# Alternating column halves in a kernel of two attention layers and two expert layers

## What was changed

In the weighted sums the two inner loops change places, so that consecutive matmuls write to alternate halves of the partitions. In both routers each matmul of 128 tokens becomes two of 64, one for each half, with the same moving operand.

```diff
                 for half in range(2):
                     pe.wait_ge(t_evac, 4 * i + 2 * u + half + 1)
-                    for b in range(2):
-                        for j in range(4 * half, 4 * half + 4):
+                    for j in range(4 * half, 4 * half + 4):
+                        for b in range(2):
                             rows = slice(b * S, (b + 1) * S)
                             last = pe.matmul(ps_o[rows, 144 * u + 18 * j:144 * u + 18 * j + 18], prT[:, u, j, rows],
                                              vx[:, g, 2 * u + b, j, :, :].rearrange("p e c -> p (e c)"), start=True, stop=True)
...
                     for v in range(2):
-                        last = pe.matmul(l_ps[:, v * E:(v + 1) * E], xnT2[:, v * P:(v + 1) * P], wr[:, :], start=True, stop=True)
+                        for half in range(2):
+                            tokens = slice(half * S, (half + 1) * S)
+                            last = pe.matmul(l_ps[tokens, v * E:(v + 1) * E], xnT2[:, v * P + half * S:v * P + (half + 1) * S], wr[:, :],
+                                             start=True, stop=True)
...
                 for u in range(4):
-                    last = pe.matmul(ps_l[:, u * E:(u + 1) * E], xnT[:, a % RING, u * P:(u + 1) * P], wr[:, :], start=True, stop=True)
+                    for half in range(2):
+                        tokens = slice(half * S, (half + 1) * S)
+                        last = pe.matmul(ps_l[tokens, u * E:(u + 1) * E], xnT[:, a % RING, u * P + half * S:u * P + (half + 1) * S], wr[:, :],
+                                         start=True, stop=True)
```

## The computation

```python
x = x + L0_xattn(layernorm(x), ctx, ctx, padding)   # 16 heads of 8, causal inside a sequence
x = x + L0_ffn(layernorm(x))                        # 16 experts, top 2 of a softmax router
x = x + L1_xattn(layernorm(x), ctx, mask)           # 2 heads of 64
x = x + L1_ffn(layernorm(x))                        # 8 experts, top 1, and a shared gated expert
# in layer 0's attention:
prob = softmax(corr)
hidden = einsum('bhqk,bhkd->bhqd', prob, vh)        # the weighted sums
# routers:
logits = xt @ Wr + br                               # layer 0, 16 columns
logits = x_ @ router.T                              # layer 1, 8 columns
```

## Where the time went without the edit

| | |
|---|---|
| time, median of 3 | 999.54 us |
| span of the profiled execution | 999.9 us |
| TensorE matmuls busy (PE) | 824.1 us, 82% |
| TensorE weight loads busy (PEld) | 691.2 us, 69% |
| VectorE busy (DVE) | 666.2 us, 67% |
| ScalarE busy (ACT) | 577.6 us, 58% |
| GpSimd busy (POOL) | 510.4 us, 51% |
| weighted sums, L626 | 2048 records, 82.6 us busy, 41.6 to 341.9 us of the span |
| layer 0 router, L679 | 128 records, 18.1 us busy |
| layer 1 router, L1437 | 128 records, 749.7 to 821.4 us of the span |

### Profiler output for the unedited kernel

The page is one execution under the profiler, slowest core; times in us unless marked ns, Lnnn a source line. Parts: engine busy times, 40 slices in busy tenths (PEclk is TensorE's granted clock), DMA queues, the critical chain, the costliest instruction groups (busy, mean ns, idle before and its releaser), DMA issues. The chain is left out here.

```text
span 999.9 us, 27967 instructions
## 1 busy us (share of the span) xinstructions
PE 824.1 (82%) x9234; PEld 691.2 (69%) x9234; DVE 666.2 (67%) x2294; ACT 577.6 (58%) x1339; POOL 510.4 (51%) x612
## 2 busy tenths in 40 slices
PE   2799999999999612999996278888859998959997
PEld 1588777777877512999995155555538887849996
DVE  6788999999899651444455389998953556425554
ACT  2688888888887401666665277777755551213332
POOL 4011155555663764444444777777200644726777
PEclk9799999999999855999999599999987999979999
DMA  6000011111118223344433233333122213244441
GB/s 213 12 18 13 19 44 40 47 42 45 48 45 252 76 64 89 127 131 132 136 121 90 65 84 82 80 82 78 43 68 87 91 66 114 107 142 138 144 122 55
DMA packets 67572, 86.33 MB, mean 86 GB/s; under 512 B 22000, under 2 KB 50037, under 8 KB 66960
## 3 DMA queue, kind: packets, MB, share of 16 engines
q1 hardware_dynamic: 47728, 44.71, 15.2%
q0 software_dynamic: 17152, 39.36, 12.1%
q10 hardware_dynamic: 2592, 0.95, 0.4%
HBM read 50.47 MB, written 35.01 MB: 85 GB/s over the span
## 5 line engine op out<-in xcount | busy, mean ns | idle before, releaser
L1163 POOL DMA_INDIRECT f_rows_in<-f_xn_all,f_pos_i x128 | 125.9, 984 | 68.8 <-DVE a_mx L394 34.7
L766 POOL DMA_INDIRECT a_got<-f_rows_out,f_pos_i x128 | 122.7, 959 | 41.5 <-issue 35.7
L1163 POOL DMA_INDIRECT f_rows_in<-f1r_xn_all,f_pos_i x64 | 61.4, 960 | 73.2 <-DVEq L1230 33.6
L1560 POOL DMA_INDIRECT out<-f1e_y,f1e_ids x72 | 76.4, 1062 | 41.4 <-DVE f1e_y L1619 24.7
L1568 POOL DMA_DIRECT2D f_rows_out<-f0e_y x80 | 43.7, 546 | 87.9 <-DVE f0e_y L1622 71.0
L1672 ACT ACTIVATE f0e_hT<-f0e_ps_h,f0e_w 128x256 f32<-128x256 f32 (+1 forms) x160 | 63.7, 449 | 38.7 <-PE f0e_ps_h L1702 38.7
L1622 DVE TENSOR_TENSOR f0e_y<-f0e_ps_y,f0e_w 128x256 f32<-128x256 f32 (+1 forms) x80 | 31.8, 397 | 80.3 <-PE f0e_ps_y L1712 80.1
L626 PE MATMUL a_ps_o<-vx,a_prT 128*64 128x18 f32 x2048 | 82.6, 215 | 2.0 <-DVE x_sb L424 2.0
L626 PEld LDWEIGHTS a_ps_o<-vx,a_prT 128*64 128x64 f32 x2048 | 78.7, 138 | 7.7 <-issue 4.5
L394 DVE TENSOR_REDUCE a_mx<-a_ps_s 128x16 f32<-128x1024 f32 x64 | 77.8, 1216 | 5.3 <-PE a_ps_s L597 5.2
L298 POOL TENSOR_TENSOR x_sb<-x_sb,bo 128x256 f32<-128x256 f32 x32 | 23.2, 726 | 112.9 <-DVE a_xn L359 112.8
(11 more groups left out here) (300 smaller groups left out, 2052.5 us busy)
## 6 DMA issues: line engine op xcount, KB each, us to landing
f1e_x<-f_rows_in SPq DMA_DIRECT2D x32, 272.0 KB, 2.8
f0e_x<-f_rows_in SPq DMA_DIRECT2D x64, 128.0 KB, 2.0
f_rows_out<-f0e_y POOLq DMA_DIRECT2D x64, 128.0 KB, 2.0
f_w<-in_f_w SPq DMA_DIRECT2D x16, 257.0 KB
x_sb<-in_x SPq DMA_DIRECT2D x4, 1024.0 KB, 6.2
ctxT<-in_ctxT SPq DMA_DIRECT2D x32, 128.0 KB, 2.1
a_ctxT<-in_ctxT SPq DMA_DIRECT2D x32, 128.0 KB
f_w<-in_f_w SPq DMA_DIRECT2D x8, 384.0 KB, 6.4
```

The source lines that it names most:

```text
L766: pool.indirect_dma_start(got[:, n, k, :], None, N.rows_out[0:N.most, :], bass.IndirectOffsetOnAxis(ap=N.pos_i[:, k, t:t + 1], axis=0)).th ...
L1163: pool.indirect_dma_start(N.rows_in, bass.IndirectOffsetOnAxis(ap=N.pos_i[:, k, t:t + 1], axis=0), self.xn_all[:, t, :], None).then_inc(se ...
L1560: pool.indirect_dma_start(rows_of_out, bass.IndirectOffsetOnAxis(ap=ids[:, n, u:u + 1], axis=0), y[:, n, u, :], None, bounds_check=B * S - ...
```

## Forecast, written ahead of the run

TensorE was taken to set the pace in layer 0's attention and the layer 1 router stage. Counting 6 to 7 us in layer 0 and 4 us in layer 1, together 10 to 11 us, 999.5 becomes about 989 us, range 982 to 997.

## Timing with the edit

About level: a run takes 0.39% less time than it did.

The changed kernel takes 997.24 us (median of 20 runs) beside 1000.32 us for the kernel before in the same comparisons: a ratio of 0.9961 with a 95% interval of 0.9949 to 0.9973. By this ratio it is 3.9 us faster (the two medians lie 3.1 us apart), where 10 to 11 us were forecast. Single runs of the changed kernel spread from 992.6 to 1000.5 us, and the profiled one, 993.31 us with a span of 991.4 us, is among the quickest; so the 8.5 us between the two spans overstate the gain, and the traces are compared stage by stage.

A forecast was written before the change was run, and what follows sets the result against it.

The forecast's parts named there:

- 12 us of relief: Layer 0: TensorE would be relieved of some 12 us by the alternated weighted sums and the split router.
- 6 to 7 us for layer 0: Layer 0: of some 12 us of TensorE relief, about 6 to 7 us were counted as gain for the kernel.
- Closer spacing of the sums: Weighted sums, layer 0: alternating halves takes 4 to 5 ns off each of 2048 records, 8 to 10 us of TensorE time.
- VectorE is close behind, at 91%: Layer 0 attention: VectorE busy 36.31 of 40 us and unchanged handovers with TensorE let only 6 to 7 us count.
- The layer 0 router saves 4 us of TensorE time: Layer 0 router: as many records as layer 1's, the same saving less some overlap with neighbours, an estimated 4 us.
- The layer 1 router saves 4.5 to 5 us of TensorE time, 4 us at the end: Layer 1 router: two 64-column records at 60 to 68 ns replace one at 101 ns, 128 times; VectorE has room.

## Looking back

### Why the prediction was wrong

The direction was right and the size was not: 10 to 11 us forecast, 3.9 us measured. **The main cause is that the time saved in the weighted sums ran into ScalarE's copies of the keys in the ordinary passes of layer 0.** A pass is the work on one group of two tiles, and it is ordinary where no matmuls of the expert ranking stand between the sums. The value projections behind the sums may not start before ScalarE's last copy of the pass is done. They started 2.26 us after the first sum before the change and 2.26 us after it, and TensorE got a new wait of 4.6 us in 21 places for that copy. With one copy fewer and a cheaper maximum on VectorE, the same alternation gained 12.9 us (993.25 to 980.35 us); without these reliefs it gained 4.2 us. The second cause is the layer 0 router: it was to bring 4 of the 12 us of relief from which the 6 to 7 us for layer 0 were counted, and split alone it made the kernel 1.3 us slower. Sums and router together thus bring 2.9 us, and over 28 passes the trace of the whole change shows 2.7 us (268.3 to 265.6 us).

- *Closer spacing of the sums, 4 to 5 ns on each of 2048 records, 8 to 10 us of TensorE time.* Right in kind and somewhat small: the starts of the 64 records of a pass went from 36 to 29 ns apart, 0.41 us in each of 32 passes, 13 us in all. The forecast had taken 34 ns from the first 61 weight loads alone.
- *"VectorE is close behind, at 91%, and the handovers between the two stay", so 6 to 7 of 12 us get through.* This is the step that failed; the layer 0 router, next, is the second. A mean busy share of VectorE stood in for the question which wait ends last behind the sums. That wait was for ScalarE, and it was already nearly as late as the sums: its copies ended at 213.63 us, the last sum started at 213.76 us. So in ordinary passes nothing got through (9.26 us before, 9.25 us with the alternated sums alone), and the gain came from the seven passes in which ranking matmuls lengthen the stretch, about 0.6 us each, 4.2 us. VectorE was second in line, not first: with the copy left out alone, the alternation gained 5.3 us; with the maximum shortened alone, 4.5 us; with both, 12.9 us. Relief of either by itself says that it is not the limit, and only the pair shows that both are.
- *The layer 0 router saves 4 us of TensorE time.* This step failed too, and in sign. Split alone, it gave a ratio of 1.0013 (0.9999 to 1.0027), an ordinary pass of layer 0 grew from 9.26 to 9.35 us, and the stretch from the transposes before the router to the projection behind it from 1.38 to 1.44 us. I had priced a narrow record by its spacing in a long row of narrow ones, 30 to 34 ns. The spacing held (28 ns), but the router's eight records stand between 128-column matmuls, and going in and coming out cost 0.1 us each, more than the narrow loads save. Without this split the kernel takes 992.41 us, 8.1 us under the kernel before by the ratio (0.9889 to 0.9949).
- *The layer 1 router saves 4.5 to 5 us of TensorE time, 4 us at the end.* Right in kind, too large in TensorE's time: 16 narrow records stand in a row there, so 0.24 us of each router is saved and 0.09 us lost before it; 0.15 us on 16 routers are 2.4 us of TensorE's time, and about half of that shows in the distance from router to router, as TensorE waits for VectorE between some of them. Alone it measured 3.5 us, with an interval of 1.3 to 5.7 us, in part by the clock, as below. With two of the four tiles split, thus four changes of width instead of two, the stretch was 1.98 us, longer than the 1.70 us of the kernel before.
- *The clock.* It was granted at 1.00 from 50 to 290 us in the traces before and after, so the missing time in layer 0 isn't there. In and just behind the layer 1 router stage it is part of the outcome, and the prediction left it out: in the trace of the kernel before it falls to half for about 3 us at 829 us, in that of the whole change it doesn't, and with the layer 1 router split alone it falls twice, for 6 us and more at 807 us and again at 827 us. The times of that kernel lie in two groups, 993.3 to 994.5 and 997.3 to 1002.1 us. What makes the clock fall or stay was not tested.

The Trainium skill, in "TensorE: Matmul & The Clock Gate", section "LDWEIGHTS (loading the stationary operand)", has the load time go with the number of columns, P / 1.2 ns. For 128 columns that is an estimated 107 ns, and the spacing of 101 ns in the layer 1 router is near it. For 64 columns it is an estimated 53 ns, by which the split of a router would bring nothing; the measured spacing is 28 to 34 ns, and it decides. The load records themselves last longer than either estimate and overlap: in the kernel before 192 ns on average at 128 columns (layer 1 router) and 137 ns at 64 (sums).

What stays open: the parts alone sum to 4.2 + 3.5 - 1.3 = 6.4 us, while the whole measured 3.9 us, and leaving out the layer 0 split was worth 4.2 us where the traces show 1.7 us of it over 28 passes. The times of the two kernels with the layer 1 router split, alone and with the sums, each lie in two groups some 6 us apart, and a trace of the upper group loses 3.2 us near one router where its clock is at half. So the gains that hold this part depend on how many executions of each group were measured, and the intervals are too wide to say whether something else is behind the difference. Nor was a kernel tried in which the copies of the keys are moved rather than left out.

### What to carry to other kernels

Before counting on faster matmuls, look in one pass for what the next matmul waits for besides them, and compare the moment at which that wait would end: here it ended 0.13 us before the last sum started, so 0.4 us of saving in each pass had nowhere to go. When two engines stand at the same distance behind a third, relieve both at once in an experiment, since either alone shows little. A narrow matmul is cheap only in the company of other narrow ones: put the price of entering and leaving (0.1 us each here) beside the saving, and split a row of 16 records rather than one of 8. When the times of a kernel lie in two groups, look at which of them its trace belongs to before explaining the median with it.

### What the runs showed of the hardware

- 64-column records that change halves from matmul to matmul start 28 to 29 ns apart, with four matmuls in a row in one half 34 to 36 ns apart; 128-column records with 8 moving columns take 101 ns. Two narrow records are thus far cheaper than a wide one, as long as nothing wide stands between. Each change between 64 and 128 columns cost about 0.1 us.
- In the kernel before, two matmul records of the value projections (L578) start before the last records of the sums (L626), though the program issues all sums first. The timeline of TensorE, before the change:

```profile
203.69 0.27 PE L578 MATMUL a_ps_p<-w0wv,ctxT 128*64 128x64 f32 x1
203.75 0.21 PE L626 MATMUL a_ps_o<-vx,a_prT 128*64 128x18 f32 x1
203.80 0.22 PE L578 MATMUL a_ps_p<-w0wv,ctxT 128*64 128x64 f32 x1
203.81 0.21 PE L626 MATMUL a_ps_o<-vx,a_prT 128*64 128x18 f32 x1
```

  The two lie in different halves of the columns. The Trainium skill, in "TensorE: Matmul & The Clock Gate", section "The mechanism", states that matmuls start and end strictly in program order; these records do not agree with it, in their starts (their ends are modelled). No experiment here was made on the order itself.
